# First products of six experts as three fp32r products of split parts

## Chip, cores and metric

The kernel runs on the 8 cores of one Trainium2 chip. Each core computes one of the 8 batch entries; the cores exchange nothing. The metric is the time of one execution in device microseconds, taken from the slowest core.

## What is computed

The reference is a two-block network with a modulated layer norm ahead of each part. Only the mixture of experts is touched by the change. For 256 tokens of width 128 it computes, with 8 experts of 512 hidden units:

```python
gate_logits = einsum('bpd,de->bpe', x, W_gate)
top_w, top_idx = top_k(gate_logits, 2);  top_w = softmax(top_w)
combine = einsum('bpke,bpk->bpe', one_hot(top_idx, E), top_w)
for e in range(E):
    h = gelu(einsum('bpd,dm->bpm', x, W_in[e]) + b_in[e])
    y = einsum('bpm,md->bpd', h, W_out[e]) + b_out[e]
    out = out + combine[..., e, None] * y
```

Ahead of it stands a linear attention, behind it a sparse attention and then a stack of 6 layers, each with a local attention and a gated feed-forward part. All inputs and outputs are fp32.

## The kernel before

Each engine has one program, written as a list in order: `pe_program` (TensorE), `act_program` (ScalarE), `dve_program` (VectorE), `pool_program` (GpSimd) and `sp_program` (DMA issues). Engines meet at semaphores only, and each engine works through its own queue in order. The four programs with arithmetic run through `attention()`, `experts()`, `sparse()`, and then the 12 units of the stack (6 layers by two halves of the tokens), which are interleaved by tables of slots.

In `experts()` TensorE first does the layer norm "b" and the gate product, then `hidden(0)`, `hidden(1)`, the modulation products of the second block, and `output(0)`. Then come two transposes of the combine weights (`cT`), the product of these with the output biases (`bout`, line 623), and the loop

```python
for ex in range(NE):
    if ex:
        output(ex)
    if ex + AHEAD < NE:
        hidden(ex + AHEAD)
```

with AHEAD = 2. So `hidden(2)` comes straight behind the bias product, then `output(1)`, `hidden(3)`, `output(2)` and so on, and the last are `hidden(7)`, `output(6)`, `output(7)`.

`hidden(ex)` (line 595) multiplies W_in of one expert, four blocks of 128x128, with h, 128x256: four fp32 products of 256 columns into two PSUM banks. An fp32 product shows as two records, each with its own weight load. ScalarE then applies gelu with the bias into a ring of three buffers, and for the experts 2 to 7 it also rounds one 512-column block of the stack's first weights to fp32r (`w_hi`, line 951), from which GpSimd forms the low part (`w_lo`, line 1608). `output(ex)` (line 606) makes eight products of 128 columns, 16 records, and VectorE adds them to the accumulator, weighted with the combine column of the expert (line 1368, two steps for each expert).

Ahead of its first accumulation VectorE works through these in order: the combine weights, the copy of their transpose (line 1354), the copy of the bias product into the accumulator (line 1356, semaphore `acc0`), the modulation values of the second block (lines 1221 to 1226), and two casts of constants (lines 1230 and 1231).

PSUM is eight banks that are handed out in turn (`bank_for`); who takes a bank again waits for the reader of its former content. For `output` that is the accumulation, for `hidden` it is ScalarE's gelu.

The stack keeps its projection weights as pairs of fp32r parts, `w_hi` and `w_lo`, in two buffers each, one for even and one for odd layers. Its products are three fp32r passes: x_hi by w_hi, x_hi by w_lo and x_lo by w_hi (lines 706, 707 and 710), 512 columns each. The buffers of layer 1 are first written in the stack.

Of the kernel before, what the change touches and what calls it, by code (L numbers as in the profile page):

```python
# [11 lines left out]
ALU = mybir.AluOpType  # L12
# [5 lines left out]
P = 128  # L18
D = 128
S = 256  # L20
# [10 lines left out]
NE, DM = 8, 512  # L31
# [132 lines left out]
class Slots:  # L164
# [42 lines left out]
    "pe_qk0 qkT0 pe_v0 vx pe_kp kp pe_qp qp pe_kv kvm pe_o0 norm0 oT0 pe_wo0 x1 pe_gate gate_in "  # L207
    "gate_d gate_exp comb pe_cT cT pe_bout acc0 pe_hid hid pe_y acc pe_accT x2 pe_hr hr pe_s1 negmax exp1 sp "
    "pe_spT spT pe_at1 x3 "
    "zpad zero_kv qp3 w_hi w_lo x_hi x_lo pe_qk raw sq sq_sum norm rot_cos rot_sin rot_add nrm pe_qkT qkT pe_v vn "  # L210
    "pe_s smax exp pe_pT pT pe_o att pe_oT oT pe_wo z_mid ln_xc ln_sq ln_var ln_sd hn pe_w1 gelu hh pe_w2 z_out "
    "final pe_out out_rows own_dve own_act "
    "ld_ident ld_x ld_first ld_rows ld_wmod0 ld_wmod0r ld_wmod1 ld_qkv0 ld_w0 ld_rf ld_const ld_gain ld_gate ld_in0 ld_in1 ld_out0 ld_out1 "
    "ld_proj ld_rest0 ld_rest1 v2_0 v2_1 st_v0 st_v1 st_out").split()

N_W0 = 5
N_PROJ = 3
N_REST = 1 + 1 + NJ
QK_EVACS = 4
# [8 lines left out]
class Kernel:  # L228
# [50 lines left out]
    def esb(self, name, shape, dt=F32, n=None):  # L279
        def one(k):  # L280
            self.size(shape, dt)
            return self.early.enter_context(self.nc.sbuf_tensor(f"{name}{k}", shape, dt))
        return one("") if n is None else [one(k) for k in range(n)]
# [12 lines left out]
    def early_buffers(self):  # L296

        esb = self.esb
        self.rows_f = esb("rows_f", [FIRST_ROWS, P])
        self.rows_m = esb("rows_m", [P, P])  # L300
        self.x_rows = esb("x_rows", [P, TC, D])
        self.const_e = esb("const_e", [P, NCONST - KEPT])
        self.gain = esb("gain", [P, 2, DEPTH, DH])
        self.wmod = [esb(f"wmod{k}", [P, 6 * D]) for k in range(2)]
        self.silu, self.sig, self.mag = esb("silu", [P, 2]), esb("sig", [P, 2]), esb("mag", [P, 4])

        self.rf_rows = esb("rf_rows", [P, F0])
        self.w_q, self.w_k, self.w_v = (esb(n, [P, D]) for n in ("w_q", "w_k", "w_v"))
        self.w_o = esb("w_o", [P, 2, D])
        self.w_rf = esb("w_rf", [P, NF])  # L310
        self.bv_b = esb("bv_b", [P, D])
        self.qkT_b = esb("e_qkT", [P, 2, S])
        self.v_ext = esb("e_vext", [P, TC, FC, 2 * KVW])
        self.kp_b = esb("e_kp", [P, TC, NF])
        self.qp_b = esb("e_qp", [P, FC, S])
        self.kv_b = esb("e_kv", [P, FC, 3 * KVW])
        self.rec_b = esb("e_rec", [P, 2 * S])
        self.oT_b = esb("e_oT", [P, 2, S])

        self.w_gate = esb("w_gate", [P, NE])  # L320
        self.w_in = esb("w_in", [P, NE, DM])
        self.w_out = esb("w_out", [P, NE, MC, D])
        self.b_out = esb("b_out", [NE, D])
        self.hid_b = esb("e_hid", [P, MC, S], n=3)
        self.acc_b = esb("e_acc", [P, TC, D])
        self.gate_b = esb("e_gate", [P, TC, 8 * NE])
        self.idx_b = esb("e_idx", [P, TC, NE], U32)
        self.cT_b = esb("e_cT", [NE, S])

        self.w_c, self.wcT, self.ones1 = (esb(n, [P, P]) for n in ("w_c", "wcT", "ones1"))  # L330
        self.wsum = esb("wsum", [P, D])
        self.sm_b = esb("e_small", [P, 64])

        self.sp_b, self.spT_b = (self.kp_b[:, 0, n * TC * S:(n + 1) * TC * S].rearrange("p (c s) -> p c s", c=TC)
                                 for n in range(2))
        self.diag = self.kp_b[:, 1, 0:2 * TC * P].rearrange("p (k c s) -> p k c s", k=2, c=TC)
        self.hr_b = esb("e_hr", [P, TC, P])
        ln = esb("e_ln", [P, 2, S], n=2)
        self.ln_buf = dict(zip("abcd", ln * 2))
        self.h_buf = {tag: esb("e_h_" + tag, [P, S]) for tag in "abc"}  # L340
# [87 lines left out]
def pe_program(k):  # L428
    pe, s = k.nc.tensor, k.s
# [146 lines left out]
    def experts():  # L576

        layer_norm("b", "x1")
        h, gt = k.h_buf["b"], k.gate_b
        COMB = slice(3 * NE, 4 * NE)  # L580
        bank = bank_for("gate", "gate_in", 1)
# [4 lines left out]
        e.then_inc(s["pe_gate"], 1)  # L586

        def hidden(ex):
            if ex % (NE // 2) == 0:
                pe.wait_ge(s[f"ld_in{ex // (NE // 2)}"], 16)  # L590
            for m in range(0, MC, 2):
                j = 2 * ex + m // 2
                bank = bank_for(("hid", j), "hid", j + 1)
                for n in range(2):
                    e = pe.matmul(bank[:, n * S:(n + 1) * S], k.w_in[:, ex, (m + n) * P:(m + n + 1) * P], h[:, :],  # L595
                                  start=True, stop=True)
                e.then_inc(s["pe_hid"], 1)

        def output(ex):
# [15 lines left out]
        bank = bank_for("cT", "cT", 1)  # L615
# [4 lines left out]
        bank = bank_for("bout", "acc0", 1)  # L620
# [575 lines left out]
def dve_program(k):  # L1196
# [125 lines left out]
    def experts():  # L1322
# [36 lines left out]
        stack_constants()  # L1359
        dve.wait_ge(s["acc0"], 1)  # L1360
        dve.wait_ge(s["comb"], 1)
        for ex in range(NE):
            dve.wait_ge(s["pe_y"], TC * (ex + 1))
            for c in range(TC):
                at = COMB.start + ex
                if ex:
                    dve.wait_ge(s["acc"], TC * (ex - 1) + c + 1)
                dve.scalar_tensor_tensor(out=acc[:, c, :], in0=tok(k.work.at["y", ex], c),
                                             scalar=gt[:, c, at:at + 1], in1=acc[:, c, :], op0=ALU.mult, op1=ALU.add)\
                    .then_inc(s["acc"], 1)  # L1370
# [494 lines left out]
```

## Time and profile before

| | |
|---|---|
| time, median of 3 runs | 343.95 us (338.57 to 349.01) |
| the profiled execution: its time | 338.95 us |
| its span, slowest core (core 6) | 337.6 us |
| spans of the 8 cores | 328.1 to 337.6 us |
| TensorE busy | 303.4 us, 90% |
| VectorE busy | 239.7 us, 71% |
| ScalarE busy | 240.0 us, 71% |
| GpSimd busy | 198.7 us, 59% |

All times in the rows are counted from the start of the core's span. PE is TensorE, PEld its weight loads, DVE VectorE, ACT ScalarE, POOL GpSimd. A TensorE record lasts longer than the distance to the next one, because matmuls are pipelined; the price of one in a row of many is the distance from start to start. PEclk is the granted clock as a share of full speed: 1.00 is 2.4 GHz and 0.50 is 1.2 GHz, and a value between the two is a window in which it changed. The stage of the experts lies between about 31 and 63 us in core 6.

### The profile page before, as it was taken

Reading aid. Unit: us, or ns where it says so; the run is one execution under the profiler, and the core shown is the slowest. Engines: PE = TensorE matmul, PEld = TensorE weight load, DVE = VectorE, ACT = ScalarE, POOL = GpSimd, SP = SyncE. Lnnn points to the kernel's source line nnn. Section 1 sums busy time; section 2 is a strip of 40 time slices with the busy share of each in tenths; the row PEclk is TensorE's granted clock in tenths of the full one; section 3 lists DMA queues with packets and bytes.
Section 4 is the critical chain, followed back from the end, with each engine's and each line's share of the span. In section 5 each row is a group of like instructions: output and inputs, shape, how many; then the busy total and the mean of one; then the engine's idle time right before and its main releaser. Section 6 shows DMA issues by size and latency. Waiting matters only on the chain.

```text
span 337.6 us, 11623 instructions; the slowest of 8 cores (328.1 to 337.6 us)
## 1 busy us (share of the span) xinstructions
PE 303.4 (90%) x4789; PEld 245.6 (73%) x4789; DVE 239.7 (71%) x496; ACT 240.0 (71%) x472; POOL 198.7 (59%) x189
## 2 busy tenths in 40 slices
PE   8798899889689899996999989999899989999896
PEld 7657799777667777674677766767677777777695
DVE  2545612376679798885788979688896979888823
ACT  3212665525549998986689888898989998888725
POOL 1209334102989688693685958769595977649000
PEclk9958999999999999998799999999999999999999
DMA  5789760510410666048632287504764092402400
GB/s 102 214 180 316 198 206 3 156 32 0 134 41 34 157 179 182 10 119 192 196 117 50 77 238 222 142 33 150 173 214 113 33 254 62 127 19 91 101 2 16
DMA packets 37793, 41.22 MB, mean 122 GB/s; under 512 B 14873, under 2 KB 24942, under 8 KB 36974
## 3 DMA queue, kind: packets, MB, share of 16 engines
q1 hardware_dynamic: 37732, 40.49, 43.9%
q8 instruction: 38, 0.62, 0.8%
q14 instruction: 13, 0.11, 0.1%
q10 hardware_dynamic: 10, 0.00, 0.0%
HBM read 34.06 MB, written 6.42 MB: 120 GB/s over the span
## 4 chain that ended last, share of the span: by engine, by line
PE 56%; DVE 16%; ACT 13%; issue 8%; POOL 3%; SPq 2%; DMA 2%; POOLq 0%; DVEq 0%; ACTq 0%
PE bank L811 7%; PE pair L780 5%; PE bank L706 5%; PE bank L710 4%; PE bank L707 4%; PE bank L766 3%; PE bank L732 3%; PE pair L606 3%; PE bank L789 3%; PE bank L837 2%; DVE rt L1438 2%; PE pair L820 2%; PE bank L595 2%; POOL rt L1626 2%; ACT kT L1073 2%
## 5 line engine op out<-in xcount | busy, mean ns | idle before, releaser
L1626 POOL TENSOR_TENSOR rt<-raw,rot 128x512 f32<-128x512 f32 x48 | 67.5, 1410 | 34.8 <-ACT raw L1039 34.1
L1608 POOL TENSOR_TENSOR w_lo<-w_raw,w_hi 128x512 fp32r<-128x512 f32 x36 | 46.7, 1299 | 55.1 <-ACT w_hi L951 55.1
L1638 POOL TENSOR_TENSOR rt<-rt,t 128x512 f32<-128x512 f32 x48 | 69.7, 1463 | 2.0
L1438 DVE SCALAR_TENSOR_TENSOR rt<-rn,rt 128x512 f32<-128x512 f32 x48 | 42.2, 880 | 4.5 <-POOL rt L1638 4.2
L1039 ACT ACTIVATE raw<-bank 128x512 f32<-128x512 f32 x48 | 28.6, 598 | 9.6 <-PE bank L710 8.7
L1424 DVE TENSOR_TENSOR t<-bank,rot 128x512 f32<-128x512 f32 x48 | 32.7, 686 | 2.3 <-ACT raw L1039 1.5
L706 PE MATMUL bank<-w_hi,x_parts 128*128 128x512 f32 x72 | 33.2, 461 | 0.9 <-DVE x_parts L1244 0.8
L732 PE MATMUL bank<-const,rt 128*128 128x128 f32 x192 | 28.9, 278 | 3.8 <-DVE rt L1438 3.8
L1431 DVE TENSOR_REDUCE rn<-sq 128x16 f32<-128x1024 f32 x24 | 29.0, 1209 | 0.2 <-ACT sq L1046 0.2
L710 PE MATMUL bank<-w_hi,x_parts 128*128 128x512 f32 x72 | 28.9, 402 | 0.0
L707 PE MATMUL bank<-w_lo,x_parts 128*128 128x512 f32 x72 | 28.7, 398 | 0.0
L780 PEld LDWEIGHTS pair<-v,pT 64*32 64x32 f32 x1536 | 17.1, 107 | 12.4 <-issue 11.1
L732 PEld LDWEIGHTS bank<-const,rt 128*128 128x128 f32 x192 | 21.3, 141 | 6.0 <-issue 4.4
L811 PE MATMUL bank<-oT,wo 128*128 128x128 f32 x192 | 24.2, 279 | 1.5 <-ACT oT L1092 1.5
L1046 ACT ACTIVATE sq<-raw 128x1024 f32<-128x1024 f32 x24 | 25.3, 1052 | 0.4
L811 PEld LDWEIGHTS bank<-oT,wo 128*128 128x128 f32 x192 | 22.4, 191 | 3.7 <-DVE t L1424 2.0
L757 PE MATMUL pair<-kT,qT 64*32 64x64 f32 x1536 | 21.4, 227 | 3.7 <-issue 3.2
L780 PE MATMUL pair<-v,pT 64*32 64x64 f32 x1536 | 21.6, 227 | 3.1 <-issue 1.6
L757 PEld LDWEIGHTS pair<-kT,qT 64*32 64x32 f32 x1536 | 17.2, 107 | 7.3 <-issue 3.6
L951 ACT ACTIVATE w_hi<-w_raw 128x512 fp32r<-128x512 f32 x36 | 22.4, 621 | 0.1
L798 PE MATMUL bank<-hn,w 128*128 128x128 f32 (+1 forms) x144 | 21.2, 285 | 0.7
L798 PEld LDWEIGHTS bank<-hn,w 128*128 128x128 f32 (+1 forms) x144 | 17.0, 178 | 4.8 <-issue 2.0
(235 smaller groups left out, 671.0 us busy)
## 6 DMA issues: line engine op xcount, KB each, us to landing
v<-v_rows SPq DMA_DIRECT2D x36, 256.0 KB, 5.2
w_raw<-in_L_ffn_Wqkv_dram SPq DMA_DIRECT2D x6, 1024.0 KB, 5.7
v_rows<-vn SPq DMA_DIRECT2D x24, 256.0 KB, 2.2
w_raw<-in_L_ffn_Wqkv_dram SPq DMA_DIRECT2D x12, 256.0 KB, 6.8
wo<-in_L_ffn_Wo_dram SPq DMA_DIRECT2D x6, 512.0 KB
v<-v_rows SPq DMA_DIRECT2D x12, 192.0 KB, 3.1
w_in<-in_L_ffn_W_in_dram SPq DMA_DIRECT2D x2, 1024.0 KB, 10.5
w<-in_L_ffn_W_dram SPq DMA_DIRECT2D x6, 341.0 KB
```

The lines of the kernel that those rows point to most:

```text
L706: pe.matmul(bank[:, :], x_hi, w_hi, start=True, stop=False)
L707: pe.matmul(bank[:, :], x_hi, w_lo, start=False, stop=False)
L710: return pe.matmul(bank[:, :], x_lo, w_hi, start=False, stop=True)
L732: e = pe.transpose(tok(bank, i), tok(k.rt, 4 * n + i), k.ident)
L757: e = pe.matmul(pair[WIN * g:WIN * (g + 1), r, i * 2 * WIN:(i + 1) * 2 * WIN], qT[rows, hp, WIN * g:WIN * (g + 1)], kT[rows, hp, k0:k0 + 2 ...
L780: e = pe.matmul(pair[WIN * g:WIN * (g + 1), r, at:at + DH], k.pT[rows, hp, WIN * g:WIN * (g + 1)], k.v2_r[c][rows, g, hp * DH:(hp + 1) * D ...
L798: e = pe.matmul(bank[0:n, h * P:(h + 1) * P], k.w1[par][:, h * DI + at:h * DI + at + n], k.hn[c][:, :], start=True, stop=True)
L811: e = pe.matmul(bank[:, 0:P], k.wo[par][:, n, :], k.oT[:, n, :], start=(n == 0), stop=(n == INNER // P - 1))
L1438: dve.scalar_tensor_tensor(out=x, in0=rn, scalar=MOST, in1=x, op0=ALU.min, op1=ALU.mult)\
L1608: pool.tensor_tensor(k.w_lo[l % 2][:, i, :], k.w_raw[:, i, :], k.w_hi[l % 2][:, i, :], ALU.subtract)\
L1626: pool.tensor_tensor(heads(k.rt[:, chunk(n)]), heads(k.raw[:, chunk(n)]), cosv, ALU.mult)\
L1638: pool.tensor_tensor(k.rt[:, chunk(n)], k.rt[:, chunk(n)], k.t2[:, chunk(n)], ALU.add)\
```

## The change

For the experts 2 to 7 (`WHOLE = 2` leaves the experts 0 and 1 as they are) each of the four fp32 products of `hidden` becomes three fp32r passes into the same bank: w_lo by h_hi, w_hi by h_hi, w_hi by h_lo. VectorE forms the parts: a cast to fp32r is the high part, and a subtraction of it from the fp32 value is the low part. The parts of h (128x256) are formed once, those of W_in (128x512) once for each of the six experts, into two alternating pairs of buffers. These and the parts of h lie in `w_hi[1]` and `w_lo[1]`, the stack's buffers of layer 1, so no memory is added. On VectorE the two steps for h and the two for expert 2 stand behind the two casts of constants and ahead of the loop of accumulations; the split of expert ex + 3 stands ahead of the accumulation of expert ex. From expert 4 on a split waits until the products that read the same buffers are done. TensorE waits in `hidden(ex)` for both steps of h and both of the expert's weights.

```diff
--- before.py
+++ after.py
@@ -207,13 +207,14 @@
     "pe_qk0 qkT0 pe_v0 vx pe_kp kp pe_qp qp pe_kv kvm pe_o0 norm0 oT0 pe_wo0 x1 pe_gate gate_in "
     "gate_d gate_exp comb pe_cT cT pe_bout acc0 pe_hid hid pe_y acc pe_accT x2 pe_hr hr pe_s1 negmax exp1 sp "
     "pe_spT spT pe_at1 x3 "
-    "zpad zero_kv qp3 w_hi w_lo x_hi x_lo pe_qk raw sq sq_sum norm rot_cos rot_sin rot_add nrm pe_qkT qkT pe_v vn "
+    "zpad zero_kv h_parts in_parts qp3 w_hi w_lo x_hi x_lo pe_qk raw sq sq_sum norm rot_cos rot_sin rot_add nrm pe_qkT qkT pe_v vn "
     "pe_s smax exp pe_pT pT pe_o att pe_oT oT pe_wo z_mid ln_xc ln_sq ln_var ln_sd hn pe_w1 gelu hh pe_w2 z_out "
     "final pe_out out_rows own_dve own_act "
     "ld_ident ld_x ld_first ld_rows ld_wmod0 ld_wmod0r ld_wmod1 ld_qkv0 ld_w0 ld_rf ld_const ld_gain ld_gate ld_in0 ld_in1 ld_out0 ld_out1 "
     "ld_proj ld_rest0 ld_rest1 v2_0 v2_1 st_v0 st_v1 st_out").split()
 
 N_W0 = 5
+WHOLE = 2
 N_PROJ = 3
 N_REST = 1 + 1 + NJ
 QK_EVACS = 4
@@ -316,6 +317,8 @@
         self.kv_b = esb("e_kv", [P, FC, 3 * KVW])
         self.rec_b = esb("e_rec", [P, 2 * S])
         self.oT_b = esb("e_oT", [P, 2, S])
+        self.in_parts = [(self.w_hi[1][:, n, :], self.w_lo[1][:, n, :]) for n in range(2)]
+        self.h_parts = self.w_hi[1][:, 2, :].rearrange("p (n s) -> p n s", n=2)
 
         self.w_gate = esb("w_gate", [P, NE])
         self.w_in = esb("w_in", [P, NE, DM])
@@ -586,14 +589,23 @@
         e.then_inc(s["pe_gate"], 1)
 
         def hidden(ex):
+            if ex >= WHOLE:
+                pe.wait_ge(s["h_parts"], 2)
+                pe.wait_ge(s["in_parts"], 2 * (ex - WHOLE) + 2)
             if ex % (NE // 2) == 0:
                 pe.wait_ge(s[f"ld_in{ex // (NE // 2)}"], 16)
             for m in range(0, MC, 2):
                 j = 2 * ex + m // 2
                 bank = bank_for(("hid", j), "hid", j + 1)
                 for n in range(2):
-                    e = pe.matmul(bank[:, n * S:(n + 1) * S], k.w_in[:, ex, (m + n) * P:(m + n + 1) * P], h[:, :],
-                                  start=True, stop=True)
+                    out, cols = bank[:, n * S:(n + 1) * S], slice((m + n) * P, (m + n + 1) * P)
+                    if ex < WHOLE:
+                        e = pe.matmul(out, k.w_in[:, ex, cols], h[:, :], start=True, stop=True)
+                    else:
+                        w_hi, w_lo = (part[:, cols] for part in k.in_parts[ex % 2])
+                        pe.matmul(out, w_lo, k.h_parts[:, 0, :], start=True, stop=False)
+                        pe.matmul(out, w_hi, k.h_parts[:, 0, :], start=False, stop=False)
+                        e = pe.matmul(out, w_hi, k.h_parts[:, 1, :], start=False, stop=True)
                 e.then_inc(s["pe_hid"], 1)
 
         def output(ex):
@@ -1359,7 +1371,25 @@
         stack_constants()
         dve.wait_ge(s["acc0"], 1)
         dve.wait_ge(s["comb"], 1)
+
+        def split_in(ex):
+            dve.wait_ge(s[f"ld_in{ex // (NE // 2)}"], 16)
+            if ex >= WHOLE + 2:
+                dve.wait_ge(s["pe_hid"], 2 * (ex - 2) + 2)
+            n = 2 * (ex - WHOLE)
+            hi, lo = k.in_parts[ex % 2]
+            dve.tensor_copy(hi, k.w_in[:, ex, :]).then_inc(s["in_parts"], 1)
+            dve.wait_ge(s["in_parts"], n + 1)
+            dve.tensor_tensor(lo, k.w_in[:, ex, :], hi, ALU.subtract).then_inc(s["in_parts"], 1)
+
+        h = k.h_buf["b"]
+        dve.tensor_copy(k.h_parts[:, 0, :], h[:, :]).then_inc(s["h_parts"], 1)
+        dve.wait_ge(s["h_parts"], 1)
+        dve.tensor_tensor(k.h_parts[:, 1, :], h[:, :], k.h_parts[:, 0, :], ALU.subtract).then_inc(s["h_parts"], 1)
+        split_in(WHOLE)
         for ex in range(NE):
+            if WHOLE < ex + 3 < NE:
+                split_in(ex + 3)
             dve.wait_ge(s["pe_y"], TC * (ex + 1))
             for c in range(TC):
                 at = COMB.start + ex
```

## Rows read from the trace of the kernel before

**Rows 1.** The page: its first line, and the busy time of TensorE.
```profile
span 337.6 us, 11623 instructions; the slowest of 8 cores (328.1 to 337.6 us)
...
PE 303.4 (90%) x4789; PEld 245.6 (73%) x4789; DVE 239.7 (71%) x496; ACT 240.0 (71%) x472; POOL 198.7 (59%) x189
```

**Rows 2.** Chain that ended last, 38 to 64 us: start us, us, what.
```profile
39.24 0.68 PE bank L623 x4
39.92 1.92 PE bank L595 x8
41.84 1.78 PE pair L606 x16
43.63 1.73 PE pair L595 x8
...
61.19 1.80 PE pair L606 x16
```

**Rows 3.** Timeline of VectorE, 39 to 44 us: start us, us, operation, [idle before].
```profile
39.96 0.42 DVE L1356 COPY e_acc<-bank 128x256 f32<-128x256 f32 x1 [0.86 <-PE bank L623]
...
41.21 0.22 DVE L1231 CAST mask_b<-const_e 128x128 bf16<-128x128 f32 x1
41.35 0.60 DVE L1368 SCALAR_TENSOR_TENSOR e_acc<-pair,e_gate,e_acc 128x128 f32<-128x128 f32 x2
```

**Rows 4.** Timeline of TensorE, first fp32r products of the stack.
```profile
80.54 0.47 PE L706 MATMUL bank<-w_hi,x_parts 128*128 128x512 f32 x1
80.84 0.39 PE L707 MATMUL bank<-w_lo,x_parts 128*128 128x512 f32 x1
...
84.54 0.40 PE L710 MATMUL bank<-w_hi,x_parts 128*128 128x512 f32 x1
84.78 0.49 PE L716 MATMUL pair<-ones_d 128*128 128x128 f32 x3
```

**Rows 5.** Four lines of VectorE: duration ns min/median/max, first and last start, form.
```profile
L1239 DVE COPY wsum<-pair x1: 292/292/292, 66.2 to 66.2; 128x128 f32<-128x128 f32 x1
...
L1244 DVE CAST x_parts<-xs x12: 226/226/228, 80.1 to 298.2; 128x128 fp32r<-128x128 f32 x12
...
L1246 DVE TENSOR_TENSOR x_parts<-xs,x_parts x12: 292/293/294, 80.3 to 298.4; 128x128 fp32r<-128x128 f32 x12
...
L1424 DVE TENSOR_TENSOR t<-bank,rot x48: 678/688/695, 82.4 to 306.1; 128x512 f32<-128x512 f32 x48
```

**Rows 6.** Timeline of TensorE: two rows of core 3, two of core 4, one of core 1.
```profile
36.01 3.58 PE L606 MATMUL pair<-w_out,e_hid 128*128 128x128 f32 x16 [3.38 <-ACT e_hid L1002]
...
40.41 0.68 PE L623 MATMUL bank<-b_out,e_cT 8*128 8x128 f32 x4 [0.60 <-DVE e_cT L1354]
...
32.57 2.03 PE L606 MATMUL pair<-w_out,e_hid 128*128 128x128 f32 x16
...
35.42 0.68 PE L623 MATMUL bank<-b_out,e_cT 8*128 8x128 f32 x4 [0.60 <-DVE e_cT L1354]
...
35.20 2.91 PE L606 MATMUL pair<-w_out,e_hid 128*128 128x128 f32 x16 [1.77 <-ACT e_hid L1002]
```

**Rows 7.** Core 3 by windows: us, busy PE PEld DVE ACT POOL, PEclk, DMA, GB/s.
```profile
36.00:38.00 2.00, 1.99 (x9) 2.00 (x10) 0.00 (x0) 1.33 (x4) 0.00 (x0) 0.50 0.66 129
38.00:40.00 2.00, 1.81 (x11) 1.50 (x9) 0.15 (x1) 0.00 (x0) 0.00 (x0) 0.68 0.93 243
```

**Rows 8.** The same view for core 1, first and last of five such windows.
```profile
36.00:38.00 2.00, 2.00 (x12) 1.92 (x12) 0.00 (x0) 0.52 (x2) 0.00 (x0) 0.53 1.27 251
...
44.00:46.00 2.00, 2.00 (x12) 2.00 (x11) 0.00 (x0) 1.36 (x3) 0.50 (x1) 0.50 0.92 285
```

**Rows 9.** Timeline of GpSimd, 36 to 62 us.
```profile
43.31 1.26 POOL L1608 TENSOR_TENSOR w_lo<-w_raw,w_hi 128x512 fp32r<-128x512 f32 x1 [6.80 <-ACT w_hi L951]
...
60.88 1.27 POOL L1608 TENSOR_TENSOR w_lo<-w_raw,w_hi 128x512 fp32r<-128x512 f32 x1 [2.25 <-ACT w_hi L951]
```

## Prediction

> **What bounds the kernel now.** I read the head of the page first: TensorE is busy for 303.4 of 337.6 us, so nothing shorter than its queue can set the time [rows 1]. The profiled execution took 338.95 us, 1.35 us more than its span. Next I read the chain of waits across the stage that is changed. From the end of the bias product at 39.92 us to the end of the last second product at 61.19 + 1.80 = 62.99 us the chain holds TensorE pieces alone, one behind the other with no gap: 1.73 us for the first products of an expert, 1.78 us for its second products, and so on [rows 2]. So in this stage each microsecond that TensorE saves or loses moves the end of the stage by as much. Behind it come the accumulator's last update, transposes, a layer norm and the sparse attention, each waiting for the one before, so nothing later has been ready early that could take up a shift.
>
> Then I read VectorE over the same stretch, because it gets all the new work. It copies the bias sum out at 39.96 us, does six small steps of modulation and two casts of constants, and comes to its first accumulation at 41.35 us; from there it works 0.60 us for each expert and otherwise waits for TensorE [rows 3]. On average VectorE has ample room. What counts is where the first new instruction can stand in its queue.
>
> **The passes.** An expert's first products are four products of 256 columns, shown as 8 fp32 records in 1.73 us, 0.43 us each [rows 2]. Six experts are changed, 24 products, and each becomes three fp32r passes of 256 columns. The trace has no fp32r pass of that width. It has 18 passes of 512 columns one behind the other, and from the second to the end they take (84.78 - 80.84) / 17 = 0.232 us each; the first takes 0.30 us, 0.07 us more, behind work of another form [rows 4]. Three prices follow for 256 columns:
> - low, 0.111 us: the second products, 16 records of two 128-column passes and a weight load each, in 1.78 us [rows 2]. Twelve passes are 1.33 us; six experts save 6 x 0.40 = 2.4 us;
> - middle, 0.116 us: half of the 512-column pass. Twelve are 1.39 us, with 0.07 us for the change of form 1.46 us; six experts save 6 x 0.27 = 1.6 us;
> - high, 0.127 us: a first-product record streams 256 columns twice in 0.216 us, the fp32r pass 512 once in 0.232 us, and I keep the whole 0.016 us as a fixed cost on top of 0.111 us. Twelve are 1.52 us, with the change of form 1.59 us; six experts save 0.8 us.
> **The wait.** The first products of expert 2 are the first to need split parts. Before, they started the moment the bias product ended, at 39.92 us. The splits of h and of W_in of expert 2 are queued on VectorE behind the copy of the bias sum, which itself waits for that bias product. So TensorE must stand still for the whole of this chain; its queue is in order, and behind the waiting product stand the second products of expert 1, whose inputs were long ready. The length:
> - from 39.92 us to the point where VectorE is free, 41.35 us [rows 3]: 1.43 us;
> - a cast of h, 256 columns. A cast of 128 columns from SBUF takes 0.226 us; copies out of PSUM take 0.292 us for 128 [rows 5] and 0.42 us for 256 [rows 3]: 0.13 us for each 128 columns and 0.16 us fixed. With the same fixed part the cast needs 0.07 us for each 128 columns: 0.30 us, and 0.44 us for the 512 of W_in. With the slope of the PSUM copies it would be 0.36 and 0.63 us;
> - two subtractions: 0.292 us for 128 columns and 0.688 us for 512 [rows 5], so 0.43 us for h and 0.69 us for W_in;
> - hand-offs: three on VectorE itself at some 0.03 us, and one to TensorE at 0.14 us: 0.23 us.
> Sum 1.43 + 0.30 + 0.43 + 0.44 + 0.69 + 0.23 = 3.5 us of idle TensorE; 3.8 us with the slower casts, 3.4 us if the second cast overlaps the end of the subtraction before it. GpSimd is idle for 6.80 us up to 43.31 us, so it doesn't disturb this chain [rows 9].
>
> **The clock behind the wait.** The kernel before holds such a wait in some of its cores. In core 3 TensorE idles for 3.38 us before the first output product, in core 4 not at all; that product starts at 36.01 and 32.57 us, 3.44 us apart, but the bias product that follows stands at 40.41 and 35.42 us, 4.99 us apart [rows 6]. The missing 1.55 us is the clock: after the idle stretch core 3 was granted 0.50 of full speed, the lower level of 1.2 GHz, and it came back within the window from 38 to 40 us [rows 7]. Core 1 idled 1.77 us at the same place [rows 6] and fell too [rows 8]. A stall of 3.5 us in every core should therefore cost 3.5 + 1.6 = 5.1 us.
>
> **What costs nothing.** The other five splits are 1.2 us each on VectorE, with 0.6 us of accumulation, against 3.2 us of TensorE work for each expert. The split of expert e + 3 is queued ahead of accumulation e, so the parts of experts 3 to 7 are ready at least one group of products ahead. Accumulations come up to 1.2 us later; the bank of the output of expert 0 is wanted again only by that of expert 2, some 3 us after its accumulation. GpSimd's six low parts of layer 0 take 1.26 us each and the last ends at 62.2 us [rows 9], while the first pass that uses them starts at 80.54 us [rows 4]: should two engines slow each other, that is the cover, and without it the cost is at most the few tenths by which a 1.26 us step stretches. No DMA moves. The idle buffers of layer 1 are first written by the stack, after the experts.
>
> **Sum.** 338.95 + 5.1 - 1.6 = 342.45 us for the profiled execution, a shift of +3.5 us or 1.0%. That execution lies near the lowest of the three times shown; their median is 343.95 us, and on it the shift gives 347.5 us, my prediction: a little slower, but inside the 2% (6.9 us) that a measurement of this kernel can tell from no change.
>
> **Rivals.**
> 1. The wait comes, the clock stays. For it: a few rows of other cores are all that says the clock will fall. Against it: both cores of [rows 6] that idled fell, the one after 3.38 and the other after only 1.77 us. Shift 3.5 - 1.6 = +1.9 us, 345.9 us.
> 2. The clock falls for long, which makes it slower by over 2%. In core 1 the granted clock was about 0.5 from 36 to 46 us [rows 8], ten microseconds that cost five. There the fall came with two further small gaps behind it, while here TensorE would have some 19 us of unbroken work, so I hold it less likely. Shift 3.5 - 1.6 + 5.1 = +7.0 us, 351 us. With the saving of 1.6 us it takes a stretch of about 10 us at half speed to pass 2%.
> 3. The passes don't get cheaper with fewer columns, and the change doesn't do what it says. If the 0.232 us are paid at 256 columns also, twelve passes are 2.8 us and six experts lose 6 x 1.05 = 6.3 us; with the wait and the clock +11.4 us, 355 us. Nothing in the rows says so: the fp32 records of 128 and 256 columns take 0.111 and 0.216 us.
> 4. The wait is hidden and only the saving is left: -1.6 us, 342.4 us. That would need VectorE to reach the splits before the bias product ends, and its queue forbids it.
>
> **How the numbers follow.** Forecast 0.62, rival 1 0.18, rival 2 0.12, rival 3 0.04, rival 4 0.04. The low end: rival 1 with the cheapest passes is +1.1 us; from the profiled execution's level 340.1 us, from the median 345.1 us; as three new runs can have their median lower than these three had, I set 341.0 us. The high end is rival 2 from the median with the saving at its least, 343.95 + 7.8, 352 us. Over 2% slower: rivals 2 and 3, 0.16. Over 2% faster: no case reaches it; 0.03 for what I haven't seen. Within 2%: 0.81.
>
> **What would show it.** One idle stretch of TensorE of 3.4 to 3.8 us ahead of the first products of expert 2, ended by VectorE's subtraction; four new VectorE records behind the two constant casts, of 0.30, 0.43, 0.44 and 0.69 us; a granted clock of 0.5 for some 3 us at about 43 us in most cores; twelve passes in about 1.4 us for each later expert, with the second products still at 1.78 us. The prediction fails if the wait is under 2 us, if the clock holds in the slowest core, or if twelve passes take over 1.7 us.

## The result, and the profile after

The changed kernel takes 352.33 us (median of 10 runs, 348.14 to 357.47), the kernel before 345.78 us in the runs beside it and the earlier ones together. Their ratio is 1.031, 95% interval 1.0189 to 1.043: slower, and clear of no change, by some three times the 1.0% of the forecast; whether it is by more than 2% the interval leaves open. The mean span of the eight cores says much the same, 333.0 us in the profile before and 343.7 us in that after. The ratio leaves out runs that a low granted clock on some cores made long, so it lies above that of the two medians (1.019), but two of the seven runs of the changed kernel that it keeps, both of r3_early_split and one of the two of r2_delay still have a pair of neighbouring cores under 0.93, and means of stretches below leave such pairs out where they are marked (6 cores) or (4 cores). The profiled execution took 350.88 us, 1.28 us more than its span.

The head of the page (busy us, share, instructions) and the row of the DMA queue of instructions (packets, MB, share):

```profile
span 349.6 us, 11695 instructions; the slowest of 8 cores (337.2 to 349.6 us)
...
PE 304.0 (87%) x4813; PEld 248.8 (71%) x4813; DVE 248.9 (71%) x510; ACT 239.8 (69%) x472; POOL 196.9 (56%) x189
...
q8 instruction: 38, 0.62, 0.8%
```

TensorE's busy time is what it was [rows 1], but its share fell from 90 to 87%: what is new is time in which TensorE does nothing.

**The stage of the experts went nearly as forecast.** TensorE in core 6 (start us, us, what, [idle before]):

```profile
39.31 0.68 PE L635 MATMUL bank<-b_out,e_cT 8*128 8x128 f32 x4 [0.60 <-DVE e_cT L1366]
43.32 0.45 PE L606 MATMUL bank<-w_hi,w_lo 128*128 128x256 f32 x1 [3.33 <-issue]
...
45.92 2.39 PE L618 MATMUL pair<-w_out,e_hid 128*128 128x128 f32 x16
48.07 0.37 PE L606 MATMUL pair<-w_hi,w_lo 128*128 128x256 f32 x1
48.27 0.27 PE L607 MATMUL pair<-w_hi 128*128 128x256 f32 x1
...
49.45 0.28 PE L608 MATMUL pair<-w_hi 128*128 128x256 f32 x1
49.57 1.95 PE L618 MATMUL pair<-w_out,e_hid 128*128 128x128 f32 x16
```

Where [rows 2] has the first product of expert 2 straight behind the bias product, TensorE now stands for 3.33 us. The twelve passes of the next expert take 49.57 - 48.07 = 1.50 us: 0.20 us for the entry, then 0.12 us each. VectorE in the same stretch shows what the 3.33 us are, and in the granted clock (PEclk, third column from the end) what came behind them:

```profile
40.02 0.42 DVE L1368 COPY e_acc<-bank 128x256 f32<-128x256 f32 x1 [0.86 <-PE bank L635]
...
41.28 0.22 DVE L1243 CAST mask_b<-const_e 128x128 bf16<-128x128 f32 x1
41.41 0.28 DVE L1386 CAST w_hi<-e_h_b 128x256 fp32r<-128x256 f32 x1
41.73 0.42 DVE L1388 TENSOR_TENSOR w_hi<-e_h_b,w_hi 128x256 fp32r<-128x256 f32 x1
42.08 0.42 DVE L1381 CAST w_hi<-w_in 128x512 fp32r<-128x512 f32 x1
42.53 0.69 DVE L1383 TENSOR_TENSOR w_lo<-w_in,w_hi 128x512 fp32r<-128x512 f32 x1
```

Windows of the same core (us, busy PE, PEld, DVE, ACT, POOL, PEclk, DMA share, GB/s):

```profile
42.00:44.00 2.00, 0.68 (x4) 0.71 (x4) 1.93 (x5) 0.00 (x0) 0.00 (x0) 0.86 0.77 160
44.00:46.00 2.00, 2.00 (x11) 2.00 (x11) 0.80 (x3) 0.84 (x2) 0.00 (x0) 0.50 0.88 219
46.00:48.00 2.00, 2.00 (x16) 2.00 (x16) 1.12 (x2) 1.36 (x3) 0.41 (x1) 0.79 0.78 257
48.00:50.00 2.00, 2.00 (x19) 2.00 (x19) 0.77 (x3) 0.88 (x3) 0.87 (x1) 1.00 0.04 13
```

The clock went to 0.50, the 1.2 GHz level, behind the idle stretch and was back at 1.00 from 48 us in this core. The first output group behind it is longer than 1.95 us in all eight cores.

**The rest of the loss lies where the change has no line.** I cut every core's span at four events: the first bias product, the last second product of the experts, and the first and the last split of the state in the stack ([rows 5] has its row of before). Means of 8 cores, us:

| | before | after | difference |
|---|---|---|---|
| start to bias product | 38.1 | 38.4 | +0.3 |
| bias product to last second product (the stage) | 23.9 | 27.4 | +3.5 |
| to the first split of the state | 17.3 | 17.4 | 0.0 |
| first to last split (the stack) | 214.1 | 220.0 | +5.9 |
| last split to the end (the tail) | 39.5 | 40.5 | +1.0 |

The stack's rows of two cores, first and last start behind the durations in ns:

```profile
L1256 DVE CAST x_parts<-xs x12: 226/226/228, 84.1 to 304.5; 128x128 fp32r<-128x128 f32 x12
...
L1256 DVE CAST x_parts<-xs x12: 226/227/229, 83.3 to 300.7; 128x128 fp32r<-128x128 f32 x12
```

They are core 1, 220.4 us (214.2 before), and core 6, 217.4 us (218.1 before): single cores scatter by some 3 us, so means of eight are compared. What is new in core 1, by its TensorE:

```profile
248.03 0.39 PE L722 MATMUL bank<-w_hi,x_parts 128*128 128x512 f32 x1
248.35 0.81 PE L792 MATMUL pair<-v,pT 64*32 64x64 f32 x58
252.41 0.43 PE L792 MATMUL pair<-v,pT 64*32 64x64 f32 x6 [3.25 <-issue]
252.77 0.79 PE L718 MATMUL bank<-w_hi,x_parts 128*128 128x512 f32 x1
...
327.25 0.79 PE L792 MATMUL pair<-v,pT 64*32 64x64 f32 x56 [0.69 <-ACT pT L1097]
328.81 0.32 PE L792 MATMUL pair<-v,pT 64*32 64x64 f32 x8 [0.77 <-issue]
```

A group of 64 small products, which holds no wait inside, is torn into 58 and 6 with 3.25 us of idle between them; "issue" says that nothing the profile shows held TensorE. Another is torn into 56 and 8 near the end. Core 1 by windows (columns as above):

```profile
246.00:248.00 2.00, 2.00 (x12) 1.70 (x11) 1.93 (x5) 1.82 (x4) 2.00 (x2) 1.00 0.97 319
248.00:250.00 2.00, 1.16 (x60) 0.65 (x58) 1.52 (x2) 1.88 (x5) 2.00 (x3) 1.00 1.01 278
250.00:252.00 2.00, 0.00 (x0) 0.00 (x0) 0.00 (x0) 0.46 (x1) 1.92 (x2) 1.00 0.78 212
252.00:254.00 2.00, 1.59 (x9) 1.23 (x10) 1.10 (x2) 0.00 (x0) 1.30 (x2) 0.57 0.07 22
```

TensorE and VectorE are dead from 250 to 252 us, the DMA engines are full ahead of it, and the clock falls behind it. All eight cores have this tear, at the same 58th product, with 2.4 to 3.7 us between products, and all eight have that at the 56th of the later group.

**What the tears have in common.** Queue q8 brings 38 transfers of 16 KB, some 1 us each, spread over the run. I counted TensorE's records (weight loads, products, waits) in order from the first. In the 18 profiles of this study 365 gaps of more than 0.25 us stand inside such groups of small products, and each stands at record 185 or 186 of a stretch of 256: the stream is used in blocks of 256 instructions, and TensorE stops where a block ends and the next can't be used yet. When TensorE goes on, the number of finished transfers is in all of them that of the block just ended, so the next one had just landed, 1.1 to 1.8 us before. The Trainium skill, Runtime: NRT & Kernel Launch, section Instruction fetch mechanics, states that instructions are refilled in 16 KiB blocks of 256 over a queue of the sequencer's own and that crossing a boundary is mostly hidden. The trace agrees with the block, and it shows crossings that are not hidden: 2.4 to 3.7 us. The change puts 54 more TensorE instructions ahead of the stack: twelve passes for eight fp32 records in each of six experts, each with its weight load, and six records of waits, so every later block ends 54 instructions earlier in the same work.

**A second wait grew with it.** The same products also wait longer for the loads of v, which they multiply. The row of the page before (core 6) and that of the page after (core 5), with the idle time before these products in the last column:

```profile
L780 PE MATMUL pair<-v,pT 64*32 64x64 f32 x1536 | 21.6, 227 | 3.1 <-issue 1.6
...
L792 PE MATMUL pair<-v,pT 64*32 64x64 f32 x1536 | 21.6, 224 | 12.4 <-DMA v<-v_rows 5.7
```

In the mean of the eight cores TensorE waits 0.4 us for these loads in the stack before and 2.6 us after.

### The profile page after: what moved, and what is told of

It reads as the page before. It is cut to its first block, busy times and chain, and to the rows that moved or that the text cites. A ratio compares the mean times of both kernels' runs of the same rounds, so it can differ in the third digit from the quotient of the medians.

```text
span 349.6 us, 11695 instructions; the slowest of 8 cores (337.2 to 349.6 us)
## 1 busy us (share of the span) xinstructions
PE 304.0 (87%) x4813; PEld 248.8 (71%) x4813; DVE 248.9 (71%) x510; ACT 239.8 (69%) x472; POOL 196.9 (56%) x189
## 4 chain that ended last, share of the span: by engine, by line
PE 53%; DVE 10%; DMA 10%; issue 9%; ACT 9%; SPq 5%; POOL 3%; ACTq 0%; POOLq 0%; DVEq 0%
DMA v<-v_rows 9%; PE pair L792 6%; PE bank L718 5%; PE bank L722 4%; PE bank L719 4%; PE bank L778 3%; PE bank L823 3%; PE pair L618 3%; PE bank L801 3%; SPq L1727 2%; PE bank L744 2%; DVE rt L1468 2%; PE pair L832 2%; POOL rt L1656 2%; PE bank L618 2%
## 5 line engine op out<-in xcount | busy, mean ns | idle before, releaser
L1656 POOL TENSOR_TENSOR rt<-raw,rot 128x512 f32<-128x512 f32 x48 | 66.7, 1394 | 34.0 <-ACT raw L1051 33.3
L1668 POOL TENSOR_TENSOR rt<-rt,t 128x512 f32<-128x512 f32 x48 | 67.9, 1427 | 4.0 <-DVE t L1454 2.1
L1468 DVE SCALAR_TENSOR_TENSOR rt<-rn,rt 128x512 f32<-128x512 f32 x48 | 45.0, 937 | 4.5 <-POOL rt L1668 4.2
L718 PE MATMUL bank<-w_hi,x_parts 128*128 128x512 f32 x72 | 32.7, 455 | 0.7 <-DVE x_parts L1256 0.6
L722 PE MATMUL bank<-w_hi,x_parts 128*128 128x512 f32 x72 | 28.6, 398 | 0.0
L823 PE MATMUL bank<-oT,wo 128*128 128x128 f32 x192 | 25.2, 286 | 3.0 <-issue 1.9
L823 PEld LDWEIGHTS bank<-oT,wo 128*128 128x128 f32 x192 | 23.2, 198 | 5.2 <-issue 4.1
L1492 DVE TENSOR_TENSOR p<-pair,sm 128x512 f32<-128x512 f32 x24 | 16.4, 685 | 6.2 <-PE pair L792 5.7
```

Of the source, the lines that this page charges most:

```text
L718: pe.matmul(bank[:, :], x_hi, w_hi, start=True, stop=False)
L722: return pe.matmul(bank[:, :], x_lo, w_hi, start=False, stop=True)
L823: e = pe.matmul(bank[:, 0:P], k.wo[par][:, n, :], k.oT[:, n, :], start=(n == 0), stop=(n == INNER // P - 1))
L1468: dve.scalar_tensor_tensor(out=x, in0=rn, scalar=MOST, in1=x, op0=ALU.min, op1=ALU.mult)\
L1656: pool.tensor_tensor(heads(k.rt[:, chunk(n)]), heads(k.raw[:, chunk(n)]), cosv, ALU.mult)\
L1668: pool.tensor_tensor(k.rt[:, chunk(n)], k.rt[:, chunk(n)], k.t2[:, chunk(n)], ALU.add)\
```

## The experiments

Two theories of the stack. **Blocks**: the 54 added instructions move the ends of blocks to places where the next block comes late. **Start**: the stack loses because it starts later, against its loads of weights and against the other cores, or by chance. For the stage there is the forecast itself: wait, clock, saving. Times of stretches are means of the eight cores of a profile; ratios are to runs of the kernel before on the same chip, with their 95% interval.

**Control.** The kernel before, unchanged.

> The kernel before, unchanged, for a second profile of its stack. From the first split of the state of the first unit to that of the last, the cores of the first profile needed 209.6 to 218.2 us (mean 212.5), those of the changed kernel 213.9 to 227.3 (mean 218.3). Theory A (the stack's length varies from execution to execution, and the first profile of the kernel before was a short one): mean about 216 us here, ratio 1.00. Theory B (the changed kernel makes the stack longer): mean about 212 us again, ratio 1.00.

Measured: stage 24.0, stack 213.9, tail 39.4 us; the profiled execution took 341.69 us, beside 338.95 us of the first. The stretches of the first profile repeat. The lengths in the expectation were cut in another way: by the events of the table the first profile has 211.5 to 218.1 us (mean 214.1) and that of the changed kernel 214.9 to 227.3 us (mean 220.0), so the stack repeats within 0.3 us and Theory B stands.

**The three terms of the stage, one run each.** First a plain delay in the kernel before, then three versions of the changed kernel: the first splits moved ahead of the combine transposes, the wait filled with idle products, and the wait without the fp32r passes.

```diff
@@ kernel before, hidden(2) @@
+            if ex == 2:
+                for _ in range(17):
+                    pe.matmul(bank[:, 0:P], k.ones_d[:, :], k.ones_d[:, :], start=True, stop=True)
```

> The kernel before with 17 idle products of 128 columns ahead of the first products of expert 2, 0.222 us each: the stack starts 3.8 us later, as in the changed kernel, with nothing else changed and the clock kept up. Leaves nothing out. Theory B1 (a later start of the stack alone makes its transfers collide differently): stack some 5 us longer, ratio about 1.026. Theory A, or a cause inside the changed kernel: stack as before, +3.8 us, ratio 1.011.

```diff
@@ changed kernel, VectorE @@
+        dve.wait_ge(s["ln_out_b"], TC)
+        dve.tensor_copy(k.h_parts[:, 0, :], h[:, :]).then_inc(s["h_parts"], 1)
...
+        split_in(WHOLE)
         dve.wait_ge(s["pe_cT"], 1)
```

> The changed kernel with the splits of h and of expert 2 moved ahead of the copy of the transposed combine weights, where VectorE waits 1.9 us. Forecast's terms: the idle of 3.3 us and the clock fall behind it (5.1 us) go, the saving of the passes (1.6 us) stays: stack starts 1.6 us before that of the kernel before, ratio 0.995 if the stack is as before. If the stack is longer for a cause that stays in this kernel (fp32r passes, the shared buffers): ratio about 1.01. The idle ahead of expert 2 is under 0.3 us.

```diff
@@ changed kernel, hidden(2), ahead of the wait @@
+                    for _ in range(14):
+                        pe.matmul(bank[:, 0:P], k.ones_d[:, :], k.ones_d[:, :], start=True, stop=True)
                 pe.wait_ge(s["h_parts"], 2)
```

> The changed kernel with 14 idle products of 128 columns (3.1 us) ahead of the wait of expert 2, so that TensorE has no idle stretch there. If the clock fall costs what the forecast says, the stack starts 1.6 us earlier than in the changed kernel, +2.2 us against the kernel before, and the granted clock stays at 1.00 from 36 to 50 us; ratio about 1.006 with the stack as before, 1.02 if the stack is longer by 5 us all the same.

```diff
@@ changed kernel, hidden @@
-                    if ex < WHOLE:
+                    if ex < NE:
                         e = pe.matmul(out, k.w_in[:, ex, cols], h[:, :], start=True, stop=True)
```

> The changed kernel with all its splits and waits, but the products of experts 2 to 7 in fp32 from the whole weights, as before; the parts are formed and not read. TensorE's program is 6 instructions longer than before, not 54. Forecast's terms: wait and clock cost 5.1 us and nothing is saved: from the bias product to the last output product 28.6 us against 23.5 before. Theory F: stack as before, 214 us; ratio 1.015. Theory S: stack about 219 us, ratio 1.03.

Measured:

| run | ratio | stage | stack | tail |
|---|---|---|---|---|
| r2_delay (6 cores) | 1.0269 (0.9998 to 1.0539) | 27.3 | 218.6 | 40.7 |
| r3_early_split (6 cores) | 1.0231 (1.0137 to 1.0326) | 22.2 | 219.7 | 40.4 |
| r4_warm | 1.0079 (1.0028 to 1.0129) | 25.3 | 216.0 | 39.4 |
| r8_wait_only | 1.0193 (1.0069 to 1.0316) | 29.1 | 215.2 | 39.4 |

TensorE in core 0 with the early splits:

```profile
38.56 0.68 PE L635 MATMUL bank<-b_out,e_cT 8*128 8x128 f32 x4 [0.60 <-DVE e_cT L1382]
39.17 0.39 PE L606 MATMUL bank<-w_hi,w_lo 128*128 128x256 f32 x1
...
40.70 1.95 PE L618 MATMUL pair<-w_out,e_hid 128*128 128x128 f32 x16
```

There is no wait, twelve passes are 1.53 us, and the stage is 1.7 us under that of before: the forecast's saving of 1.6 us alone. With the wait filled the clock holds in seven cores (core 0, windows); in core 3 it had fallen ahead of the bias product (0.57 from 36 to 38 us):

```profile
40.00:42.00 2.00, 1.93 (x17) 1.77 (x16) 1.85 (x5) 0.56 (x2) 0.00 (x0) 1.00 0.75 189
42.00:44.00 2.00, 2.00 (x20) 2.00 (x20) 1.18 (x3) 1.52 (x4) 0.40 (x1) 1.00 0.89 268
```

and the stage is 25.3 us, 2.1 us less than after (25.1 us without core 3, 2.3 us less): that is what the clock cost, where 1.6 us were forecast. Without the passes the stage is 29.1 us, 5.2 us over before, for wait and clock together, where 5.1 us were forecast (5.6 us over before in the seven cores whose clock stood at 1.00 there). So each term of the stage is shown by itself. Two rows decide about the stack. r3_early_split has a shorter stage than before and begins its stack no later (78.9 us in the mean for 79.4), and still its stack takes 219.7 us; it has the 54 instructions and the tear at block 26 in seven cores. r8_wait_only begins its stack at 84.0 us, later than the changed kernel (83.2 us), with only six instructions more than before, and its stack takes 215.2 us with no tear at block 26. So a late start is neither needed for the long stack nor enough for it, and Start fails as its main cause. r2_delay speaks the other way: its stack and ratio are what its expectation gave for a later start (some 5 us, 1.026), though its interval reaches 1.00. With 68 more instructions it has no tear at block 26 but smaller ones at blocks 31, 36 and 37, less than its long stack needs; the part on why the prediction was wrong comes back to it.

**Only the number of instructions.** Products of one column on idle inputs, far ahead of the experts (14 fp32 products are 28 products and 28 weight loads, about 1 us in all): 56 or 112 more instructions in the kernel before, 56 in the changed kernel, 56 and 112 in the version with early splits. One more has 200, of which 34 products stand in the wait.

```diff
@@ TensorE, linear attention @@
         bank = bank_for("kv", "kvm", 1)
+        for _ in range(14):
+            pe.matmul(bank[0:32, 500:501], k.ones_d[:, 0:32], k.ones_d[:, 0:1], start=True, stop=True)
```

> The kernel before with 14 tiny products (32x1, 56 instructions, some 1.5 us in a place where TensorE mostly idles) ahead of the linear attention's sums, nothing else. Theory F (TensorE's instructions arrive in blocks of 256, and the changed kernel moves the block ends by 54 instructions into the stack's fastest stretches): the block ends lie as in the changed kernel, the stack is 4 to 6 us longer, mean about 219 us from first to last split where the two profiles of before show 214.1 and 213.9, and the last unit is 1 us longer; ratio about 1.015. Theory S (the later start of the stack, or chance, lengthens it): mean 214 us, ratio 1.00 to 1.005.

> The changed kernel with 50 tiny products (200 instructions), 16 of them at the place of r5 and 34 in the idle stretch ahead of expert 2. With the 54 instructions of the change the block ends are back where the kernel before has them. Theory F: stack back to about 214 us, tail 39.4 us, so that only the stage's own +3.5 us stay (less if the tiny products keep the clock up): ratio about 1.01. Theory S: stack about 219 us as in the changed kernel, ratio 1.02 to 1.03.

> The changed kernel with the 14 tiny products of r5 and nothing else: 56 instructions, so that the block ends lie 110 instructions from those of the kernel before, as in r4 and r7. Wait, clock and passes stay as in the changed kernel. Theory F: stage +3.5 us, stack 214 to 216 us, ratio 1.010 to 1.015, about what was forecast. Theory S: stack 220 us, ratio 1.03 as measured for the change.

> The kernel before with 28 tiny products (112 instructions, 2 us, of which about one should be hidden): block ends as in r4, r7 and r9 within two instructions. Theory F: stack 214 to 216 us, tail 39.4 us, in contrast to 217.2 and 40.2 of r5 with half as many; ratio about 1.00 to 1.005, where r5 gave 1.025. If adding instructions as such costs, the ratio is above that of r5.

> The kernel of r3 (splits of h and expert 2 moved ahead, no idle stretch) with the 14 tiny products of r5: block ends as in r4, whose stack had few stalls. Theory F: stack about 215 us, stage 1.7 us shorter than before: ratio 0.99 to 1.00, the best of all. Theory S: stack about 220 us as in r3, ratio 1.015 to 1.02.

> r7 a second time with more rounds: ratio 0.995 (0.99 to 1.00). Against r10, which has the same block ends, it should be 1.7 us shorter in the stage of the experts and alike in the stack.

> The kernel of r3 with 28 tiny products: block ends 166 instructions from those of the kernel before, a place that no kernel here has had. Theory F gives no direction, only that the stalls inside the groups of 64 small products stand at other products than in r3 and r7, again at one and the same remainder of 256; ratio anywhere from 0.99 to 1.02. Theory S: as r11.

Measured ("more" is the sum of added TensorE instructions, "tears" the cores with over 1 us lost at block 26):

| run | more | ratio | tears | stack | tail |
|---|---|---|---|---|---|
| r5_before_56_more | 56 | 1.0247 (1.0151 to 1.0343) | 6 | 217.2 | 40.2 |
| r6_after_200_more | 254 | 1.016 (1.0044 to 1.0276) | 0 | 215.8 | 39.4 |
| r9_after_56_more | 110 | 1.0144 (1.0102 to 1.0187) | 0 | 214.0 | 39.7 |
| r10_before_112_more | 112 | 1.0091 (1.0046 to 1.0135) | 0 | 215.6 | 39.6 |
| r7_early_56_more | 110 | 0.9964 (0.9916 to 1.0012) | 1 | 214.0 | 39.4 |
| r11_early_56_again | 110 | 0.9965 (0.9924 to 1.0006) | 2 | 214.4 (6 cores) | 40.1 (6 cores) |
| r12_early_112_more | 166 | 1.0004 (0.9916 to 1.0091) | 0 | 214.1 (6 cores) | 39.3 (6 cores) |

Three ratios came out above what was expected by Blocks: r5 (1.025 for 1.015), r6 (1.016 for 1.01) and r10 (1.009 for 1.000 to 1.005); the stack of r5 grew by 3.1 us where 4 to 6 us were expected. The kernel before with 56 idle instructions has the tear of the changed kernel in six cores, at the same place but for one product (57 and 7, since it adds 56 and not 54). Three of them:

```profile
251.00 0.44 PE L782 MATMUL pair<-v,pT 64*32 64x64 f32 x7 [2.69 <-issue]
...
248.55 0.31 PE L782 MATMUL pair<-v,pT 64*32 64x64 f32 x7 [2.97 <-issue]
...
247.24 0.31 PE L782 MATMUL pair<-v,pT 64*32 64x64 f32 x7 [2.14 <-issue]
```

The changed kernel with 56 more has groups of 64 there again, and its stack is as short as before's. Core 1, TensorE and the split of the state:

```profile
240.72 0.86 PE L794 MATMUL pair<-v,pT 64*32 64x64 f32 x64
...
244.25 0.86 PE L794 MATMUL pair<-v,pT 64*32 64x64 f32 x64
```

```profile
L1258 DVE CAST x_parts<-xs x12: 226/226/228, 83.6 to 296.8; 128x128 fp32r<-128x128 f32 x12
```

Doing more idle work thus makes the changed kernel faster: 1.0144 for 1.031, with the stack at 213.2 us in this core for 220.4, though it starts at 83.8 us in the mean, later than that of the changed kernel. The same 56 instructions lengthen the mean stack of the one kernel by 3.1 us and shorten that of the other by 6.0 us: Blocks is shown. What is left of the change is +1.4 to +1.6%, of which the forecast had 1.0.

**Why the block comes late.** Ahead of the tear SyncE issues the last load of the projection weights (core 1 of the changed kernel):

```profile
244.24 0.35 SPq L1712 DMA_DIRECT2D w_raw<-in_L_ffn_Wqkv_dram  x1
244.64 1.05 SPq L1716 DMA_DIRECT2D w_raw<-in_L_ffn_Wqkv_dram  x2
```

The 16 KB transfer that TensorE needs begins at 249.9 us, when it has stopped already. To see whether it queues behind this load, the load of the last layer, or those of layers 1 to 5, is cut to 128 KB.

```diff
     def load_projections(l):
...
+        if l == 5:
+            sp.dma_start(raw[:, 0, 0:P], w[:, 0:P]).then_inc(s["ld_proj"], 16)
+        else:
+            sp.dma_start(raw[:, 0:4, :].rearrange("p n e -> p (n e)"), w[:, 0:2 * INNER]).then_inc(s["ld_proj"], 16)
```

> The changed kernel, with the last load of the projection weights (layer 5, 1.5 MB) cut to 128 KB; the numbers of that layer are computed from what the buffer held, so the output isn't the reference's, while every other instruction stays. This load moves at about 245 us, in the stretch where TensorE stops 2.4 to 3.7 us at the end of its block 26. Theory (the 16 KB transfer of instructions waits behind that load): the stop at block 26 is under 0.7 us in at least six cores, the transfer begins earlier against the stop before it, and the stack from the first to the last split of the state shrinks from 220.0 us to about 216 to 217 us in the mean of the cores. Rival (the transfer is asked for too late, whatever else moves): the stop stays at 2.4 us or more and the stack at about 220 us. The stop at block 37 stays in both.

> The kernel before with the same cut of the last load of the projection weights (layer 5 is then computed from what the buffer held, so the output isn't the reference's). It has no stop over 1 us there. Both theories: the stack within 1 us of 214.0 us. It is the reference for the run of the changed kernel with the same cut: by the theory that one is 5 to 6 us above it, by the rival 9 to 10 us.

> The changed kernel with the loads of the projection weights of layers 1 to 5 cut to 128 KB each (these layers are computed from what the buffer held, so the output isn't the reference's). Theory: the stops at blocks 14 and 26, which stand in stretches with these loads, are mostly gone, and the mean sum of stops in a core falls from 5.7 us to under 2.5 us, with that at block 37 left. Rival: the sum stays above 4 us.

> The changed kernel, unchanged, on the same chip, to show how far the places of the stops repeat. Theory and rival alike: stops of over 2 us at block 26 and of over 0.5 us at block 37 in nearly all cores, stack about 220 us, 1.03 times the kernel before. If the stop at block 26 is missing here, its absence in the other runs says nothing.

Measured: r13_after_small_last_load 1.0192 (1.0101 to 1.0283), stack 217.1, tail 40.2 us; r14_before_small_last_load stack 215.6, tail 39.4 us; r15_after_small_loads (4 cores) stack 215.2, tail 40.3 us; r16_after_again 1.0212 (1.0082 to 1.0342), stack 218.6, tail 40.7 us (6 cores; 220.0 and 40.6 us in all eight). With the last load cut, no core loses 0.25 us or more at block 26. Core 1 with the cut:

```profile
239.82 0.40 PE L722 MATMUL bank<-w_hi,x_parts 128*128 128x512 f32 x1
...
241.00 0.78 PE L792 MATMUL pair<-v,pT 64*32 64x64 f32 x55 [0.54 <-issue]
...
244.37 0.86 PE L792 MATMUL pair<-v,pT 64*32 64x64 f32 x64
```

```profile
240.00:242.00 2.00, 1.47 (x68) 1.07 (x68) 1.91 (x4) 1.97 (x4) 1.77 (x2) 1.00 0.21 55
242.00:244.00 2.00, 2.00 (x12) 1.69 (x11) 1.96 (x4) 1.66 (x4) 2.00 (x3) 1.00 0.08 19
```

The end of block 26 lies in the whole group at 244.37 us now; the gap of 0.54 us at the 9th product belongs to block 25. In all eight cores the transfer begins while TensorE is at record 44 to 55 of block 26; in the changed kernel with its full load it began in all eight at record 186, the very end. The kernel before shows the same: with the full load the transfer began at record 148 to 181 in its first profile and at 13 to 153 in its second, both without this tear, and with the load cut at 5 to 9. Nothing but the load was altered, so it is the load that holds the transfer up; in what way, by shared DMA engines or another, isn't shown. The mean loss by tears falls from 5.7 us for each core (3.7 us in the control r16_after_again) to 2.2 us. From the bias product on this profile is 5.8 us above r14_before_small_last_load (3.5 in the stage, 1.5 in the stack, 0.8 in the tail), as expected, though the stack of r14 is 1.6 us longer than the 214.0 us expected, not within 1 us. With all five loads cut the tears are 1.9 us, but that at block 14, which was expected to go, stays (0.55 us in the mean for 0.71), and so does that at block 37, which meets none of these loads, and with it the longer tail. The control r16_after_again kept the long stack but not the tear in every core: five of eight have 1.7 to 3.9 us, one 0.5, two none. Its expectation of nearly all cores missed: in four cores the transfer began at record 186, in the others at 13 to 70. Its ratio of 1.0212 isn't clear of the 1.0144 of r9_after_56_more, so in the whole time the gain of r9 is clear against the first measurement of the changed kernel alone.

Over all 18 profiles, with the same cores left out, 26 cores with over 1 us lost at block 26 have a mean stack of 219.5 us, 104 without have 215.1 us.

## Why the prediction was wrong

- **The wait** was right: 3.33 us of idle TensorE for 3.5, with casts and subtractions of 0.28, 0.42, 0.42 and 0.69 us for 0.30, 0.43, 0.44 and 0.69.
- **The clock** was right in kind, in every core, and too cheap: 2.1 to 2.3 us by r4_warm for 1.6.
- **The stage** is these three together: +3.5 us in the means and +3.5 us in the forecast. That they meet so closely is partly luck: in the seven cores whose clock stood before, the stage grew from 23.5 to 27.5 us, by 4.1 us, and in core 1, whose clock had fallen there before the change [rows 8], it went from 26.9 to 26.5 us. Of the rivals none came; the time of rival 2 was reached and passed, but with a clock that was back by 48 us, so for another reason.
- **The step that failed** is "Behind it come the accumulator's last update, transposes, a layer norm and the sparse attention, each waiting for the one before, so nothing later has been ready early that could take up a shift", and the sum that rests on it: it carries the stage's shift to the end one for one and has no term for the stack. The shift did reach the stack unchanged (17.3 and 17.4 us between), but there the same instructions took 5.9 us longer, and the tail 1.0 us. The prediction counted the added passes, weight loads and waits by their time alone. They are also places in TensorE's stream of instructions, whose block ends they move; at one of them the next block stands behind a load of 1.5 MB. "No DMA moves" holds for the transfers that the kernel issues, but not for these. Together that adds about 2% to the forecast's 1%. Of the 4.8 us between the 347.5 us of the forecast and 352.33 us, 1.8 us are the kernel before itself, whose median went from 343.95 to 345.78 us with more runs.
- **What makes up the 5.9 us.** Over the cores, 1 us of tears goes with 1.3 us of stack. Tears ahead of the tail rose by some 3 us in the mean (from 2.0 and 1.6 us in the two profiles of before to 4.9 us). Two more terms of the stack grew: TensorE's waits for loads of v, from 0.4 and 1.0 to 2.6 us, and the time that the granted clock fell short of full speed (one less the clock, summed over the stack), from 1.3 and 1.1 to 2.6 us. If I start from the 214.0 us of the two profiles of before and add what a profile has more of the three, one for one, I come within 1 us of the mean stack of each of the 18 (220.4 us for the changed kernel's 220.0). This is an account after the fact. It covers r2_delay also, where the waits for v are 3.5 us and the clock's term is 2.8 us: 218.3 us for 218.6.
- **What is not settled.** No run was made to show why the waits for v grew. They are 2.4 us in r8_wait_only and 3.1 us in r4_warm, which have no tear at block 26, so a part of Start may hold for them. What delays the block at the tail wasn't tried, and neither was what delays that at block 14.

The version with early splits and 56 idle instructions beats the changed kernel (0.9964 and 0.9965 for 1.031). Whether it beats the kernel before isn't shown, as both intervals take in 1.

## What to carry to other kernels

A change that adds instructions to a long unrolled queue has a second cost besides their time: it shifts where the blocks of the stream end in all the work behind it, so look in the profile for gaps inside groups that hold no wait and ask which bulk load is under way there. When a kernel grows slower at a place that the change doesn't touch, run the old kernel with as many idle instructions added; here that cost 2.5% by itself (1.5 to 3.4%). New operands of TensorE belong ahead of the last thing that their engine waits for: the same splits a few steps earlier in VectorE's queue turned 3.5 us of loss into 1.7 us of gain in the stage.

## What the runs showed of the hardware

- TensorE's instructions arrive in transfers of 16 KB, 38 in the run, and 365 of 365 gaps inside groups of small products stand at the end of a stretch of 256 records. TensorE went on 1.1 to 1.8 us after the landing. A late one cost up to 3.9 us, more than the 1 us of the transfer.
- A load of 1.5 MB issued by SyncE delays such a transfer: in the changed kernel the transfer began at record 186 of the running block with it and at 44 to 55 without, in the kernel before at 13 to 181 with it (16 cores) and at 5 to 9 without (8).
- 56 idle instructions of about 1 us in all made the kernel before 2.5% slower, and the same number made the changed kernel faster (1.0144 for 1.031).
